# Softmax row products moved from ScalarE to GpSimd, weight splits in pieces, output-weight scales one pair earlier

### What does this kernel compute?

```python
x = x + attn(layernorm(x))            # heads: q, k, v = h @ Wq, h @ Wk, h @ Wv
# scores = q @ k.T * 128**-0.5 + mask, mask 0 where |i-j| < 32 or i < 16 or j < 16, else -inf
# out = softmax(scores) @ v ; then out @ Wo
x = x + ffn(layernorm(x))             # gelu(h @ w1q.T + b1) @ w2q.T + b2
# w1q, w2q: clip(round(w / mean|w|), -1, 1)
```

### What does the change do?

The row product goes from ACT to POOL, as a product of two tensors. POOL's three 768-wide split operations per head become nine of 256, three after each of the rows of steps 1 to 3; consumers wait for each matrix (K, Q, V) by itself, and the loads of the next weights wait for the last piece. The normalisation of the global rows `ge` goes from DVE to ACT. The search for the largest new weight, and the chain that makes the scales from it, each move to a later step. The output-weight scales are made in the last pair but one, with a transpose and a product with ones on TensorE in place of the all-reduce on POOL, and POOL splits output weights through the last pair, one operation after each row. The sums for the ternary thresholds are also added over partitions on TensorE.

```diff
             def phase(p, a, loads, projects):
                 if loads:
-                    sp.wait_ge(s_wsp, p * 2 + a + 3)
+                    sp.wait_ge(s_wlo, (p * 2 + a + 2) * 3)
                     load(p * 2 + a + 4, a)
                 if projects:
...
-            def split(h, a, w, scales, projected):
-                pool.wait_ge(s_ch, scales)
-                pool.wait_ge(s_wsp, h)
-                if projected is not None:
-                    pool.wait_ge(s_pj, projected)
-                pool.sem_inc(s_due[1], 1)
-                w = w.rearrange("p m c n -> p m (c n)")
-                by = iv[:, 0 if projected is None else 1, 1, a, :].rearrange("p (m n) -> p m n", n=1).to_broadcast(
-                    [P, 3, KC * DH])
-                hi = wsp[:, a, 0, :, :, :].rearrange("p m c n -> p m (c n)")
-                lo = wsp[:, a, 1, :, :, :].rearrange("p m c n -> p m (c n)")
-                nc.gpsimd.tensor_tensor(wsc[:, :, :], w, by, ALU.mult).then_inc(s_wk, 1)
-                nc.gpsimd.tensor_tensor(hi, w, by, ALU.mult).then_inc(s_wk, 1)
-                pool.wait_ge(s_wk, h * 2)
-                nc.gpsimd.tensor_tensor(lo, wsc[:, :, :], hi, ALU.subtract).then_inc(s_wsp, 1)
+            def split(h, a, w, which, i):
+
+                m, part = divmod(i, 3)
+                w = w[:, m, :, :].rearrange("p c n -> p (c n)")
+                by = iv[:, which, 1, a, m:m + 1].to_broadcast([P, KC * DH])
+                hi = wsp[:, a, 0, m, :, :].rearrange("p c n -> p (c n)")
+                lo = wsp[:, a, 1, m, :, :].rearrange("p c n -> p (c n)")
+                if part == 0:
+                    pool.wait_ge(s_wlo, h * 3 - 3 + m)
+                    nc.gpsimd.tensor_tensor(wsc[:, m, :], w, by, ALU.mult).then_inc(s_wk, 1)
+                elif part == 1:
+                    nc.gpsimd.tensor_tensor(hi, w, by, ALU.mult).then_inc(s_wk, 1)
+                else:
+                    pool.wait_ge(s_wk, h * 6 - 4 + m * 2)
+                    nc.gpsimd.tensor_tensor(lo, wsc[:, m, :], hi, ALU.subtract).then_inc(s_wlo, 1)
+
+            def norm(n, b):
+
+                pool.wait_ge(s_rc, n + 1)
+                nc.gpsimd.tensor_tensor(pr[:, b, 0:KEYS], pr[:, b, 0:KEYS], ri[:, b:b + 1].to_broadcast([P, KEYS]),
+                                        ALU.mult).then_inc(s_nm, 1)
+
+            def phase(p, a, splits):
+                for st in range(ST):
+                    norm(unit(p, a, st + 2), st % 2)
+                    if splits and st == 1:
+                        pool.wait_ge(s_ch, p * 9 + 16)
+                        pool.wait_ge(s_pj, blk(p, a, 0))
+                    if splits and st in (1, 2, 3):
+                        for i in range(3):
+                            split(p * 2 + a + 2, a, wst[:, a, :, :, :], 1, st * 3 - 3 + i)
 
...
-            split(1, 1, wfirst[:, 1, :, :, :], 7, None)
+            pool.wait_ge(s_ch, 7)
+            for i in range(9):
+                split(1, 1, wfirst[:, 1, :, :, :], 0, i)
+            norm(0, 0)
+            norm(1, 1)
             with pool.Fori(0, LAST) as p:
-                for a in range(2):
-                    split(p * 2 + a + 2, a, wst[:, a, :, :, :], p * 9 + 16, blk(p, a, 0))
-
-            pool.wait_ge(s_gs, 2)
-            nc.gpsimd.partition_all_reduce(gs[:, 1:2], gs[:, 0:1], P, RMAX).then_inc(s_gsar, 1)
-            pool.wait_ge(s_womx, NPAIR + 2)
-            nc.gpsimd.partition_all_reduce(wo1[:, 1:2], wo1[:, 0:1], P, RMAX).then_inc(s_woar, 1)
-            pool.wait_ge(s_womx, NPAIR + 6)
-            pool.wait_ge(s_wsp, NH)
-            for i in range(WOP // 3):
+                phase(p, 0, True)
+                phase(p, 1, True)
+
+            pool.wait_ge(s_wlo, 3 * (NH - 1))
+
+            def wo(j):
+
+                i, part = divmod(j, 3)
                 hs = slice(i * 3, i * 3 + 3)
-                if i:
-                    pool.wait_ge(s_wopl, i * 3)
                 by = wos[:, hs].rearrange("p (m n) -> p m n", n=1).to_broadcast([P, 3, D])
-                nc.gpsimd.tensor_tensor(wsc[:, :, :], wo_st[:, hs, :], by, ALU.mult).then_inc(s_wopl, 1)
-                nc.gpsimd.tensor_tensor(wo_sp[:, 0, hs, :], wo_st[:, hs, :], by, ALU.mult).then_inc(s_wopl, 1)
-                pool.wait_ge(s_wopl, i * 3 + 2)
-                nc.gpsimd.tensor_tensor(wo_sp[:, 1, hs, :], wsc[:, :, :], wo_sp[:, 0, hs, :], ALU.subtract).then_inc(s_wopl, 1)
-
-            pool.wait_ge(s_tq, 2)
-            nc.gpsimd.partition_all_reduce(tq[:, :, 1], tq[:, :, 0], P, RADD).then_inc(s_tqar, 1)
+                if part == 0:
+                    if i:
+                        pool.wait_ge(s_wopl, i * 3)
+                    nc.gpsimd.tensor_tensor(wsc[:, :, :], wo_st[:, hs, :], by, ALU.mult).then_inc(s_wopl, 1)
+                elif part == 1:
+                    nc.gpsimd.tensor_tensor(wo_sp[:, 0, hs, :], wo_st[:, hs, :], by, ALU.mult).then_inc(s_wopl, 1)
+                else:
+                    pool.wait_ge(s_wopl, i * 3 + 2)
+                    nc.gpsimd.tensor_tensor(wo_sp[:, 1, hs, :], wsc[:, :, :], wo_sp[:, 0, hs, :], ALU.subtract).then_inc(s_wopl, 1)
+
+            for st in range(2 * ST):
+                if st + 2 < 2 * ST:
+                    norm(unit(LAST, 0, st + 2), st % 2)
+                if st == 0:
+                    pool.wait_ge(s_womx, NPAIR + 6)
+                if st < WOP:
+                    wo(st)
+
             pool.wait_ge(s_wo, 48)
...
-            def norm(p, a, t):
-                n = unit(p, a, t)
-                b = t % 2
-                act.wait_ge(s_rc, n + 1)
-                nc.scalar.activation(pr[:, b, 0:KEYS], pr[:, b, 0:KEYS], ACT.Copy, scale=ri[:, b:b + 1]).then_inc(s_nm, 1)
-
...
                     nc.scalar.activation(pt[:, s % 2, 0, :], tp[s % 2][:, 0:2 * P], ACT.Copy).then_inc(s_hi, 1)
-                    if s + 1 < ST or follows:
-                        norm(*((p, a, s + 1) if s + 1 < ST else (p + a, 1 - a, 0)))
...
                     if s + 2 < ST or follows:
                         exp(*((p, a, s + 2) if s + 2 < ST else (p + a, 1 - a, s + 2 - ST)))
+                    if a == 1 and s == 0:
+                        act.wait_ge(s_gr, p + 1)
+                        nc.scalar.activation(ge[:, :], ge[:, :], ACT.Copy, scale=gri[:, :]).then_inc(s_gn, 1)
...
             def lastscales(s):
 
-                if s == 0:
+                if s == 1:
+                    wolargest(NH - 4)
+                elif s == 2:
                     wolargest(NH - 2)
                     V.tensor_reduce(gs[:, 4:5], b1c[:, :], AX.X, ALU.max, apply_absolute_value=True).then_inc(s_gs, 1)
-                elif s == 1:
+                elif s == 3:
                     dve.wait_ge(s_womx, NPAIR)
                     V.tensor_tensor(woz[:, :], wom[:, :], invv[:, :], ALU.mult).then_inc(s_womx, 1)
                     dve.wait_ge(s_gs, 1)
-                    V.tensor_scalar(gs[:, 0:1], gs[:, 4:5], float(D), None, ALU.max).then_inc(s_gs, 1)
+                    V.tensor_scalar(lm[:, 1:2], gs[:, 4:5], float(D), None, ALU.max).then_inc(s_gs, 1)
                     dve.wait_ge(s_womx, NPAIR + 1)
-                    V.tensor_reduce(wo1[:, 0:1], woz[:, :], AX.X, ALU.max).then_inc(s_womx, 1)
-                elif s == 2:
-                    dve.wait_ge(s_woar, 1)
-                    V.tensor_scalar(wo1[:, 2:3], wo1[:, 1:2], TINY * TINY, None, ALU.max).then_inc(s_womx, 1)
-                    dve.wait_ge(s_gsar, 1)
-                    V.tensor_scalar(gs[:, 5:6].bitcast(I32), gs[:, 1:2].bitcast(I32), 0x7F800000, None,
+                    V.tensor_reduce(lm[:, 0:1], woz[:, :], AX.X, ALU.max).then_inc(s_womx, 1)
+                elif s == 4:
+                    dve.wait_ge(s_wt, 2 * NPAIR + 1)
+                    V.tensor_reduce(lx[:, :], tp[0][0:2, 2 * P:3 * P], AX.X, ALU.max).then_inc(s_lm, 1)
+                    dve.wait_ge(s_lm, 1)
+                    V.tensor_scalar(ld[:, :], identf[0:2, 0:2], lx[:, :], None, ALU.mult).then_inc(s_lm, 1)
+                elif s == 6:
+                    dve.wait_ge(s_wt, 2 * NPAIR + 2)
+                    V.tensor_copy(lb[:, :], tp[0][:, 3 * P:3 * P + 2]).then_inc(s_lm, 1)
+                    dve.wait_ge(s_lm, 3)
+                    V.tensor_scalar(wo1[:, 2:3], lb[:, 0:1], TINY * TINY, None, ALU.max).then_inc(s_womx, 1)
+                    V.tensor_scalar(gs[:, 5:6].bitcast(I32), lb[:, 1:2].bitcast(I32), 0x7F800000, None,
                                     ALU.bitwise_and).then_inc(s_gs, 1)
                     dve.wait_ge(s_womx, NPAIR + 3)
                     V.tensor_scalar(wo1[:, 3:4].bitcast(I32), wo1[:, 2:3].bitcast(I32), 0x7F800000, None,
                                     ALU.bitwise_and).then_inc(s_womx, 1)
+                elif s == 7:
...
-                    if splits and a == 1 and s == 6:
-                        chain(0, p + 2, 1, tp[0][0:6, 2 * P:3 * P], None)
+                    if splits and a == 1 and s == 7:
```

(64 more changed lines are left out.)

### What does the profiler show before the change?

The page is one execution under the profiler, slowest core; times in us unless marked ns, Lnnn a source line. Parts: engine busy times, 40 slices in busy tenths (PEclk is TensorE's granted clock), DMA queues, the critical chain, the costliest instruction groups (busy, mean ns, idle before and its releaser), DMA issues.

```text
span 435.7 us, 12858 instructions
## 1 busy us (share of the span) xinstructions
PE 381.9 (88%) x4536; PEld 287.1 (66%) x4536; DVE 325.1 (75%) x983; ACT 277.0 (64%) x740; POOL 98.2 (23%) x90
## 2 busy tenths in 40 slices
PE   0488989989998999899899989989995799998797
PEld 0256657758675876667586757758674678895266
DVE  6967778887887787888778888876887616935872
ACT  1337867867787688678778877877776720043750
POOL 3404120440214042104403130440039300012000
PEclk9999989999998999999989999998996579999999
DMA  8700211111121012112101210010100050000002
GB/s 247 200 13 18 57 45 23 47 23 36 27 53 47 6 34 51 36 27 53 47 0 27 53 47 18 15 26 2 29 19 13 2 193 2 2 2 0 2 24 74
DMA packets 29515, 17.81 MB, mean 41 GB/s; under 512 B 7600, under 2 KB 29232, under 8 KB 29488
## 3 DMA queue, kind: packets, MB, share of 16 engines
q1 hardware_dynamic: 29488, 17.45, 14.9%
HBM read 11.67 MB, written 1.05 MB: 29 GB/s over the span
## 4 chain that ended last, share of the span: by engine, by line
PE 38%; ACT 21%; issue 20%; DVE 16%; DVEq 1%; DMA 1%; SPq 1%; ACTq 0%
PE pj L1189 10%; PE pj L994 8%; PE pj L1001 5%; ACT v L441 3%; PE oo L1242 3%; PE oo L1053 3%; ACT pr L449 3%; ACT pr L456 3%; PE ss L1018 3%; DVE ri L677 2%; ACT ge L441 2%; ACT q L441 2%; ACT ot L461 2%; DVE am L592 2%; PE tp L1029 2%
## 5 line engine op out<-in xcount | busy, mean ns | idle before, releaser
L994 PE MATMUL pj<-xT,wsp 128*128 128x512 f16 x384 | 98.5, 395 | 8.5 <-DVE xT L633 4.4
L456 ACT ACTIVATE pr<-pr,ri 128x208 f32<-128x208 f32 x128 | 59.6, 466 | 57.3 <-DVE ri L677 55.9
L740 DVE TENSOR_TENSOR pt<-tp,pt 128x256 f16<-128x256 f32 x128 | 52.6, 411 | 20.4 <-ACT pt L469 19.4
L359 POOL TENSOR_TENSOR wsc<-wst,iv 128x768 f32<-128x768 f32 x14 | 20.6, 1469 | 207.3 <-DVE iv L617 141.2
L994 PEld LDWEIGHTS pj<-xT,wsp 128*128 128x128 f16 x384 | 34.6, 101 | 47.5 <-issue 7.1
L1018 PEld LDWEIGHTS ss<-k,q 128*128 128x128 f16 x1152 | 63.6, 100 | 1.8
L1018 PE MATMUL ss<-k,q 128*128 128x128 f16 (+2 forms) x1152 | 63.3, 198 | 0.0
L449 ACT ACTIVATE pr<-ssc,mn 128x208 f32<-128x208 f32 x128 | 59.2, 462 | 4.4 <-DVE mn L668 3.7
L1029 PE MATMUL tp<-identf,pr 128*128 128x128 f32 x128 | 40.5, 316 | 19.0 <-ACT pr L456 19.0
L469 ACT ACTIVATE pt<-tp 128x256 f16<-128x256 f32 x128 | 48.0, 375 | 13.3 <-PE tp L1030 12.1
L668 DVE CUSTOM_DVE_ANT_0 ssc<-ss,mask,sc 128x208 f32<-128x208 f32 x128 | 54.1, 422 | 0.0
(11 more groups left out here) (146 smaller groups left out, 624.1 us busy)
## 6 DMA issues: line engine op xcount, KB each, us to landing
wo_st<-in_L_attn_Wo_dram SPq DMA_DIRECT2D x1, 2048.0 KB, 9.0
vext<-v SPq DMA_DIRECT2D x32, 64.0 KB, 2.0
wst<-in_L_attn_Wk_dram SPq DMA_DIRECT2D x14, 128.0 KB, 2.2
wst<-in_L_attn_Wq_dram SPq DMA_DIRECT2D x14, 128.0 KB, 2.2
wst<-in_L_attn_Wv_dram SPq DMA_DIRECT2D x14, 128.0 KB, 2.3
vext<-v SPq DMA_DIRECT2D x32, 48.0 KB, 1.9
x_sb<-_attn_hidden_states_dram SPq DMA_DIRECT2D x2, 512.0 KB, 4.7
vext<-v SPq DMA_DIRECT2D x32, 32.0 KB, 2.1
```

Of the source, the lines that this page charges most:

```text
L456: nc.scalar.activation(pr[:, b, 0:KEYS], pr[:, b, 0:KEYS], ACT.Copy, scale=ri[:, b:b + 1]).then_inc(s_nm, 1)
L740: V.tensor_tensor(pt[:, s % 2, 1, :], tp[s % 2][:, 0:2 * P], pt[:, s % 2, 0, :], ALU.subtract).then_inc(s_lo, 1)
L994: last = mm(pj[:, bank, :], wsp[:, a, lw, m, c, :], xT[:, c, lx, i * 512:(i + 1) * 512], start=n == 0, stop=n == len(passes) - 1)
```

### How long did it take before?

| what | value |
|---|---|
| median of 3 runs | 436.71 us (435.98 to 436.73) |
| the profiled execution, its own time | 437.45 us |
| its span | 435.7 us |
| mean granted TensorE clock | 0.957 |
| PE / DVE / ACT / POOL busy | 381.9 / 325.1 / 277.0 / 98.2 us |

### Faster or slower?

The edit cost 4.3% of the run time.

The changed kernel takes 456.9 us (median of 4 runs, 452.99 to 461.75) against 436.5 us before: ratio 1.043, 95% interval 1.038 to 1.048. It is slower by 4.3%, some 19 us. One of the four runs, 461.75 us at a granted clock of 0.944, was slow; the other three have a median of 455.1 us, and the experiments are compared with that. The profiled execution took 455.12 us, its span is 453.3 us.

A forecast was written before the change was run, and what follows sets the result against it. TensorE was taken to set the attention stage's pace and latency to bound the last head. From 436.7 us, 3.5 us over seven pairs and 3.3 us in the last head came off: 430 us, range 422 to 437 us.

The forecast's parts named there:

- Where the loads land: Second head of a pair: loads follow unit 5's reciprocal by 2.3 us, plus 1.5 us issuing and 2.2 us to landing.
- When the search is reached: Second head of a pair: DVE's search for the largest weight would be held 1.4 us by the later loads.
- What of it reaches TensorE: Attention stage: 0.5 us a pair taken back from the gain for the late loads, over seven pairs.
- The gain in the steps: Attention stage: 1.0 us a pair won as rows leave ACT's queue and the `ge` product leaves DVE.
- The last head: Last head, bound by latency: 1.1 us won at the first unit, 1.2 us at `ge`, 1.0 us at L725; 3.3 us.
- The tail: After the last head: stays full on TensorE, busy 40.70 of 41.00 us, with no gain counted.
- The other side: Late loads hold DVE 2 us or more in both heads, POOL's pieces delay rows: 447 us; chance of slower 0.09.

### Why was the prediction wrong: late loads cost 18 to 23 us where 3.5 were counted?

The prediction was 430 us, faster by 6.7 us; measured were 456.9 us (455.1 without the longest of the four runs), slower by some 19 us. It forecast the wrong side.

**Main cause.** The changed kernel starts the loads of the next weights only after the last of nine split pieces, which stands on POOL behind the row product of step 3. DVE's search for the largest of these weights waits for them in the second head of each of the six pairs that load weights: 21.3 us of waiting on DVE, where the kernel before had none. DVE works in order, so the reciprocal of unit 7 stood behind the search, POOL's row behind that, and TensorE idled 17.4 us at this point in six pairs. With the search made on weights already in memory, and all else as in the change, the kernel took 432.1 us in place of 455.1. With the nine pieces, and so the loads, one step earlier and the search on its true weights, it took 440.0 us. With such late loads alone added to the old kernel, that took 454.0 us in place of 436.2.

**Where the loads land: right in the sum, by luck in its terms.** The prediction summed the path from the reciprocal of unit 5 to the landing: 2.3 us to the first issue, 1.5 us of issuing and 2.2 us to landing, 6.0 us. The trace shows 191.71 to 197.95 us, 6.2 us, but made up otherwise. The first issue came after 3.0 us (194.73 us), as the last three pieces took 1.9 us where a third of the 768-wide operations would be 1.5 us; the third load was issued 1.0 us behind the first, not 1.5, and landed 2.2 us later. The Trainium skill (DMA: Bandwidth & Descriptors, Anatomy of one DMA) puts the fixed part of a DMA at about 2.0 us, fitted on the path through GpSimd; the loads here are issued on another engine, and the 2.2 to 2.3 us from issue to landing in this case's profile are near it.

**When the search is reached: the step that failed.** The prediction had DVE wait 1.4 us, so it took the search to be reached 4.6 us after that reciprocal, and it gives no source for this. In the old timeline DVE came to this place, step 5 of the second head, 4.2 us after the reciprocal of unit 5 (221.64 to 225.81 us), with the search itself still in step 4:

```profile
221.64 0.15 DVE L677 RECIPROCAL ri<-rs 128x1 f32<-128x1 f32 x1
...
223.85 0.94 DVE L592 TENSOR_REDUCE am<-wst 128x3 f32<-128x768 f32 x1
...
225.62 0.19 DVE L655 TENSOR_TENSOR ot<-pj,ot 128x32 f32 x1
```

The change takes the search's 0.9 us out of step 4, and DVE came to it at 194.47 us (its start 197.95 less the 3.48 us of waiting), 2.8 us after the reciprocal at 191.71. The wait was 3.48 us, two and a half times the estimate, and 3.4 to 3.9 us in all six pairs.

**What of it reaches TensorE: the mis-sized term.** The prediction took 0.5 us a pair of this wait off the gain, in seven pairs, and gave no reason why so little should reach TensorE. TensorE idled 2.83 us in the same place: its queue is in order, too, and waited for the next row. 17.4 us in six pairs are 2.9 us a pair, six times the term. In time the wait cost more still: the six pairs took 3.7 us less each with the search on resident weights. A part of this goes with the granted clock, which was 0.96 in two of the six pairs of the changed kernel (43.1 and 43.3 us; the others 41.1 to 41.8) and in one of the six with the search on resident weights (39.9 us; the others 37.4 to 38.3).

**The scale chain: left out of the sum.** The change also puts the last two steps of the chain, the reciprocal and the diagonals that the broadcast needs, into step 0 of the next pair. TensorE waited 8.8 us for them in six pairs. With them back in the old pair (the search on resident weights in both) the kernel went from 432.1 to 423.0 us. In the profiled executions of the two, 11.8 us apart, 6.7 us lie in the six pairs, and 5.2 us in the seventh, at a granted clock of 1.00 against 0.88; what the chain has to do with the clock is not shown. The prediction had no term for it.

**The seventh pair: left out of the sum.** This pair loads no weights, and it still took 42.8 us in place of 38.7. The scales of the output weights are made in it now, and TensorE idled 2.2 us for DVE's maximum and 1.5 us for the late chain; the granted clock was 0.92 against 0.96 before. With the search on resident weights and the chain in the old pair the same wait of 2.2 us was there, at a clock of 1.00, and the pair took 39.1 us. How the 4.1 us divide between waits and clock is not shown.

**The gain in the steps: too small, and in part of another origin.** The prediction counted 1.0 us a pair for rows that no longer stand in ACT's queue and for the global product off DVE. With the late loads and the late chain both taken out, the six pairs took 37.2 us on average in place of 39.2, so 2.0 us a pair were won. With the rows back on ACT in that kernel they took 37.9 us: the move of the rows is worth 0.7 us a pair, the rest of the change 1.3 us, and no run takes the global product apart from that rest. In time the move of the rows was 7.6 us (430.6 against 423.0) of a gain of 13.2 us (436.2 against 423.0); the seventh pair has 3.5 us of the difference in the profiled executions, at a granted clock of 0.92 with the rows on ACT and 1.00 with them on POOL. The wait that the prediction aimed at, TensorE's for ordinary rows, fell from 8.9 to 2.0 us in six pairs of the changed kernel, although the product is longer on POOL (532 ns against 468). But with no late loads and no late chain TensorE waits for rows about as long with them on POOL as on ACT (4.4 and 4.8 us between 72 and 308 us), so how the move wins its 0.7 us is open. In the changed kernel as it stands, putting the rows back on ACT won nothing (456.9 against 455.1 us).

**The last head: 2.1 us won, 3.3 us predicted.** The prediction counted 1.1 us at the first unit, 1.2 us at the product on the global rows and 1.0 us at DVE's products on output weights. From the first to the second row transpose it took 2.6 us before and 1.6 us after, 1.0 us won. From the second to the third it took 4.23 us before (330.44 to 334.67) and 4.49 us after (349.58 to 354.07), so the 1.2 us did not come. On DVE the product on the global rows had held the row of the third unit; on ACT it holds the split of an output weight, on which DVE's next product and with it the same reciprocal wait. From the third transpose to the last 1.4 us were won (13.8 and 12.4 us), with DVE's products on output weights at 0.59 us on average in place of 1.24. In the changed kernel:

```profile
351.27 1.15 ACT L509 ACTIVATE ge<-ge,gri 64x1024 f32<-64x1024 f32 x1
352.32 0.49 ACT L529 ACTIVATE wo_sp<-wo_st,wos 128x256 f16<-128x256 f32 x1
...
352.85 0.48 DVE L759 SCALAR_TENSOR_TENSOR wo_sp<-wo_st,wos,wo_sp 128x256 f16<-128x256 f32 x1 [1.62 <-ACT wo_sp L529]
353.25 0.16 DVE L702 RECIPROCAL ri<-rs 128x1 f32<-128x1 f32 x1
...
354.07 0.47 PE L1070 MATMUL tp<-identf,pr 128*128 128x128 f32 x1 [3.25 <-POOL pr L371]
```

**The tail: right.** TensorE stayed full there, 40.33 us of 41.00.

**The other side: named, and under-weighted.** The prediction's rival was late loads that hold DVE 2 us or more in both heads of a pair, together with POOL's pieces delaying rows and a last head no faster, at 447 us with a chance of 0.09. Late loads were the right mechanism, but in the second head alone (in first heads DVE waited 0.7 us at most); the last head did gain, and the price of 1.5 us a pair was too low.

### What carries over to other kernels?

When a change moves an operation to another step, read the arrival times from the order after the move: take the moved operation's own time out of the step that it left, then see what reaches its new place, and when. A load whose start is tied to the last use of a buffer inherits every delay of that use, so splitting the use into pieces spread over steps delays the load by those steps; sum it to the landing, and ask which in-order engine reads it first. A wait on an engine that is idle a third of the time, as DVE is here (busy 67% of the span), is not covered by that idleness if the next reciprocal, row or scale stands behind it.

### What did the runs show of the hardware?

- DVE operations on SBUF alone stretch beside a POOL product that began before them. The 64x1024 product on DVE took 1.96 us when it began 0.2 us after a POOL product. It took 0.74 us when it began 0.1 us before one, and that POOL product of 768 elements took 1.97 us in place of 1.47. The 128x256 product with two SBUF operands took 1.24 us on average before. After, it took 0.48 us twice with POOL idle, and 0.79 and 0.61 us where the last 0.5 and 0.3 us of a POOL product stood beside it. The Trainium skill (GPSIMD Engine Reference, Specifications) says that the two engines share their SBUF interfaces, and that DVE instructions with two SBUF inputs or in a two-port mode contend; these rows agree. An operation of DVE with an input in PSUM did not change: the lo part of a row took 411 ns before and 416 ns after, with POOL busy 98.2 and 176.2 us.
- A POOL product has a part that does not shrink with its width: 1.47 us for 768 elements, 0.61 us for 256 and 0.53 us for 208. Three pieces of 256 take 1.83 us where one of 768 took 1.47 us, and the row product, which the prediction put at 0.45 us, took 0.53 us.
- The granted clock of the last head was low in both kernels, 0.55 (328 to 349 us before) and 0.65 (347 to 367 us after), where 1 and 0.5 are the two levels, 2.4 and 1.2 GHz. The same row transpose took 0.28 and 0.33 us ahead of the drop and 0.47 to 0.48 us behind it. The drop came with an idle time of TensorE, 1.9 us before and 3.25 us after. Such an idle time did not always bring one: in the seventh pair of the changed kernel 2.2 us of it, at 318 us, were followed by a clock of 0.50 from 320 to 325 us; with the search on resident weights and the chain in the old pair the same 2.2 us, at 288 us, left the clock at 1.00; and so did the 2.83 us at 200 us in the changed kernel.
